# A fused attention and expert kernel: other places for register loads, counting matmuls and GpSimd work

**Profile.** One profiled execution on the slowest core, in us unless ns is written; L12 is line 12 of the kernel. 1 busy time (PEld: TensorE's weight loads), 2 busy tenths in 40 slices (PEclk: granted clock), 3 DMA queues, 4 the chain that ended last, 5 costly groups with the idle time before them and its releaser, 6 DMA issues.

```text
span 290.3 us, 7633 instructions
## 1 busy us (share of the span) xinstructions
PE 272.8 (94%) x2515; PEld 244.8 (84%) x2515; DVE 200.7 (69%) x664; ACT 165.8 (57%) x444; POOL 139.1 (48%) x259
## 2 busy tenths in 40 slices
PE   7899999999999999999999999999999999999960
PEld 3668898888888888987789999999798899889960
DVE  4578589999999999889879976874526444444530
ACT  3333457777677777776497656874547255524540
POOL 2426245777777775454688444432223233204330
PEclk9799999999999999999999999999999999999996
DMA  6999998010101555455232242411111112111220
GB/s 140 290 269 358 375 372 297 38 40 37 39 37 40 182 183 182 147 185 182 87 99 82 90 117 69 132 44 57 57 59 27 44 52 70 57 38 53 65 63 15
DMA packets 19853, 34.62 MB, mean 119 GB/s; under 512 B 2518, under 2 KB 14612, under 8 KB 19801
## 3 DMA queue, kind: packets, MB, share of 16 engines
q1 hardware_dynamic: 15513, 21.28, 23.0%
q0 software_dynamic: 4144, 12.62, 13.7%
q10 hardware_dynamic: 144, 0.07, 0.1%
HBM read 27.60 MB, written 6.75 MB: 118 GB/s over the span
## 4 chain that ended last, share of the span: by engine, by line
PE 78%; DVE 9%; POOL 4%; issue 3%; DMA 2%; SPq 1%; ACT 1%; DVEq 0%; POOLq 0%; ACTq 0%
PE pS L1823 20%; PE pB L1897 16%; PE pB L1599 11%; PE pT L1509 6%; PE pB L1619 6%; PE pA L1509 4%; PE pS L1553 3%; PE pA L1532 2%; PE pT L1532 2%; DMA cst<-in_consts_dram 2%; DVE mx L900 2%; PE pT L1629 2%; DVE Pb L908 1%; POOL zin L439 1%; PE pT L1848 1%
## 5 line engine op out<-in xcount | busy, mean ns | idle before, releaser
L1823 PE MATMUL pS<-znf,W1c 128*128 128x128 f32 x576 | 71.2, 277 | 0.0
L1823 PEld LDWEIGHTS pS<-znf,W1c 128*128 128x128 f32 x576 | 67.2, 192 | 3.1 <-issue 2.5
L1897 PE MATMUL pB<-W2p,hT 128*128 128x256 f32 x408 | 53.3, 285 | 0.1
L456 POOL DMA_INDIRECT out_dram<-yo,idxs x17 | 17.5, 1027 | 70.4 <-DVE yo L1303 67.4
L1897 PEld LDWEIGHTS pB<-W2p,hT 128*128 128x128 f32 x408 | 49.4, 189 | 1.7 <-issue 1.2
L1599 PEld LDWEIGHTS pB<-VB,PT 128*128 128x128 f32 (+1 forms) x320 | 38.1, 192 | 3.0 <-issue 3.0
L741 ACT ACTIVATE hA<-pS,b1s 128x128 f32<-128x128 f32 x72 | 20.5, 368 | 35.2 <-PE pS L1823 33.7
L1599 PE MATMUL pB<-VB,PT 128*128 128x51 f32 (+1 forms) x320 | 39.5, 272 | 0.8 <-DVE xs L930 0.3
L1275 DVE TENSOR_SCALAR hA<-pS,b1s 128x128 f32<-128x128 f32 x72 | 20.2, 344 | 24.8 <-PE pS L1823 24.8
L603 ACT ACTIVATE Pb<-Pb 128x616 f32<-128x616 f32 x32 | 23.0, 717 | 19.0 <-DVE Pb L908 19.0
L752 ACT ACTIVATE hT<-hA 128x512 fp32r<-128x512 f32 x36 | 23.1, 646 | 12.4 <-DVE hA L1275 11.8
(11 more groups left out here) (271 smaller groups left out, 498.7 us busy)
## 6 DMA issues: line engine op xcount, KB each, us to landing
W1s<-in_L_ffn_W_dram SPq DMA_DIRECT2D x8, 1024.0 KB, 10.8
W2s<-in_L_ffn_W_dram SPq DMA_DIRECT2D x8, 1024.0 KB, 11.7
rows_dram<-pay POOLq DMA_DIRECT2D x16, 260.0 KB, 2.4
xs<-in_x_dram SPq DMA_DIRECT2D x3, 512.0 KB, 7.2
W2s<-in_sel_dram SPq DMA_DIRECT2D x1, 385.0 KB
zin<-rows_dram,idxg POOLq DMA_INDIRECT x21, 3.5
out_dram<-yo,idxs POOLq DMA_INDIRECT x17, 2.7
W1s<-in_L_xattn_wk_dram SPq DMA_DIRECT2D x1, 256.0 KB, 3.2
```

Of the source, the lines that this page charges most:

```text
L1823: t = e.matmul(pS[:, 2 * (s % 2) + n, 128 * c:128 * c + 128], W1c[k][n][:, 128 * c:128 * c + 128], znf[s % 2][:, 128 * k:128 * k + 128], s ...
L1897: t = e.matmul(o, hT[s % 2][a][:, 128 * c:128 * c + 128], W2p[b_][c // 2][:, D * (c % 2):D * (c % 2) + D], start=False, stop=(c == 7 and a ...
```

**Old kernel.**

| what | value |
|---|---|
| time, median of 3 | 295.84 us (292.12 to 296.26) |
| the profiled execution | 292.12 us, span 290.3 us |
| granted clock of TensorE, mean | 0.984 |
| busy: PE, PEld, DVE, ACT, POOL | 94%, 84%, 69%, 57%, 48% |
| chain that ended last: PE, DVE, POOL, issue | 78%, 9%, 4%, 3% |

**Reference program.**

```python
x = x + tanh(g_xattn) * attention(layernorm(x), ctx, ctx, mask, wq, bq, wk, bk, wv, bv, wo, bo)   # 16 heads of 16, causal
# the experts, on xt = layernorm(x) of the new x
logits = xt @ Wr + br                      # [2048, 8]
gates  = max(softmax(logits)); idx = argmax(logits)
xn = layernorm_again(xt) * ln_g + ln_b
h  = relu(xn @ W1[idx] + b1[idx])          # 256 -> 1024
y  = (h @ W2[idx] + b2[idx]) * gates       # 1024 -> 256
x  = x + tanh(g_ffn) * y
```

**Modification.** On VectorE both registers of a slot (expert number, and whether it is new) are loaded ahead of the branch, for every slot; slot 0 loads only the first. `W2_lows(1)` goes from ahead of `low(1, 0)` to behind the row numbers `idxg[KA:NS]`. On TensorE `counts(2)` and `ranks(2)` go from between `hidden(1, 0)` with `transpose_z(2)` and `hidden(1, 1)` to ahead of `hidden(1, 0)`; the rest of that stretch is now `slot(0)`, which issues the same work. On GpSimd `gate(y - 1)` and `rstd2(z)` go ahead of `gather(2)`.

```diff
--- before.py
+++ after.py
@@ -411,8 +411,8 @@
                 e.tensor_scalar(pay[:, i % 3, 512:513], L3[:, 4:5], tg[:, 1:2], None, ALU.mult).then_inc(
                     g["pool_gate"], 1)
 
-            def store_row(i):
-                if i not in GATES_DVE:
+            def store_row(i, gate_too=True):
+                if i not in GATES_DVE and gate_too:
                     gate(i)
                 e.wait_ge(*gated(i))
                 e.wait_ge(g["act_z"], i + 1)
@@ -519,9 +519,10 @@
             gather(0)
             rstd2(y)
             gather(1)
+            gate(y - 1)
+            rstd2(z)
             gather(2)
-            rstd2(z)
-            store_row(y - 1)
+            store_row(y - 1, gate_too=False)
             e.wait_ge(g["pe_PV"], NT)
             gather(3)
             store_row(y)
@@ -1239,21 +1240,18 @@
                 if n - 3 in GATES_DVE:
                     gate(n - 3)
 
-            r_of, is_new = {}, {}
-
-            def expert(s):
-                return e.value_load(slot_e[0:1, s:s + 1], min_val=0, max_val=E - 1)
-
-            def new_expert(s):
-                is_new[s] = e.value_load(slot_new[0:1, s:s + 1], min_val=0, max_val=1)
+            r_of = {}
+
+            def regs(s):
+                r_of[s] = (e.value_load(slot_e[0:1, s:s + 1], min_val=0, max_val=E - 1),
+                           e.value_load(slot_new[0:1, s:s + 1], min_val=0, max_val=1) if s else None)
 
             def W1_copy(s, k, n):
                 e.tensor_copy(W1c[k][n][:, :],
-                              W1s[:, bass.ds(r_of[s] * 2048 + 1024 * k + 512 * n, 512)]).then_inc(g["dve_W1"], 1)
+                              W1s[:, bass.ds(r_of[s][0] * 2048 + 1024 * k + 512 * n, 512)]).then_inc(g["dve_W1"], 1)
 
             def W1_copies(s):
-                with e.If(is_new[s] > 0):
-                    r_of[s] = expert(s)
+                with e.If(r_of[s][1] > 0):
                     e.wait_ge(g["pe_h"], 2 * (s - 1) + 1)
                     W1_copy(s, 0, 0)
                     W1_copy(s, 1, 0)
@@ -1264,7 +1262,7 @@
 
             def W2_low(s, c):
                 e.wait_ge(g["act_W2h"], 4 * s + c + 1)
-                e.tensor_tensor(W2p[1][c][:, :], W2s[:, bass.ds(r_of[s] * 2048 + 512 * c, 512)], W2p[0][c][:, :],
+                e.tensor_tensor(W2p[1][c][:, :], W2s[:, bass.ds(r_of[s][0] * 2048 + 512 * c, 512)], W2p[0][c][:, :],
                                 ALU.subtract).then_inc(g["dve_W2l"], 1)
 
             def relu(s):
@@ -1315,8 +1312,7 @@
                 if s > 1:
                     W2_lows(s)
                 if s + 2 < NS:
-                    if s > 1:
-                        new_expert(s + 2)
+                    regs(s + 2)
                     W1_copies(s + 2)
                 if s + 1 < NS:
                     relu(s + 1)
@@ -1368,10 +1364,10 @@
             own.up()
             together(rank(1))
             e.wait_ge(g["dve_slot"], 1)
-            r_of[0] = expert(0)
+            regs(0)
             for x_ in range(E):
                 e.wait_ge(d_W[x_], 32)
-            new_expert(1)
+            regs(1)
             W1_copies(1)
             logits(z)
             together(router(z))
@@ -1383,7 +1379,7 @@
             W2_low(0, 3)
             low(0, 0)
             low(0, 1)
-            new_expert(2)
+            regs(2)
             W1_copies(2)
             more = rank(2)
             e.wait_ge(g["pe_rank"], 3)
@@ -1439,10 +1435,8 @@
                                 cv("t1")[:, i0:i1].unsqueeze(2).broadcast_to([128, i1 - i0, NK]),
                                 ALU.mult).then_inc(g["dve_R1"], 1)
             relu(1)
-            W2_lows(1)
             low(1, 0)
             low(1, 1)
-            new_expert(3)
             e.wait_ge(g["dve_own"], t_cs)
             e.tensor_reduce(ef[:, KA:NS], cs, AX.X, ALU.add).then_inc(g["dve_own"], 1)
             t_ef = own.up()
@@ -1450,6 +1444,7 @@
             e.tensor_copy(idt, ids[:, 1, :]).then_inc(g["dve_own"], 1)
             e.wait_ge(g["dve_own"], own.up())
             e.tensor_tensor(idxg[:, KA:NS], idt, ids[:, 0, :], ALU.add).then_inc(g["dve_idxg"], 1)
+            W2_lows(1)
             e.wait_ge(g["dve_own"], t_ef)
             e.tensor_scalar(slot_e[:, KA:NS], ef[:, KA:NS], float(E - 1), None, ALU.min)
             e.tensor_scalar(ef[:, KA:NS], ef[:, KA:NS], float(E - 1), None, ALU.min).then_inc(g["dve_own"], 1)
@@ -1965,12 +1960,9 @@
             hidden(0, 0)
             transpose_z(1)
             hidden(0, 1)
-            hidden(1, 0)
-            transpose_z(2)
             counts(2)
             ranks(2)
-            hidden(1, 1)
-            output(0, (0, 1))
+            slot(0)
             slot(1)
             rest_ids()
             slot(2)
```

**After the run.** The edit cost 0.95% of the run time.

| what | before | after |
|---|---|---|
| time, median of 20 | 295.42 us | 297.77 us |
| profiled execution | 292.12 us, span 290.3 us | 298.13 us, span 296.3 us |
| granted clock of TensorE, mean | 0.984 | 0.971 |
| from the last projection to output(1) | 18.69 us | 21.25 us |
| from the last projection to the last output | 132.33 us | 134.75 us |

The changed kernel takes 1.0095 times as long, 95% interval 1.0069 to 1.0119, which on 295.42 us is 2.8 us (2.0 to 3.5).

The account below looks back on a forecast made before the run. TensorE was taken to bound the kernel where the change acts. 295.84 us plus 3.5 us for the later output(1) gave 299.3 us, put at 299.0 us as loads may partly hide; range 295.0 to 301.5 us.

Parts of the forecast that it names:

- TensorE is full from there to the end, so a wait there is added to the end: TensorE from 148 us to the last slot: almost no gap, so any wait made there is added to the end.
- The count waits 1.7 us for the one-hot, half of it because of a third register load worth 0.8 us: Counting matmuls ahead of hidden(1, 0): TensorE reaches them at 152.2 us, the last tile's one-hot comes at 153.9 us.
- Output(1) is released by the late tick, 3.5 us later than before: Output(1) on TensorE: waits for W2_lows(1), now behind idxg, until about 167.3 us instead of starting at 163.77 us.
- the loads' exposed time: VectorE ahead of idxg: the two added register loads delay it by 1.4 us counted as exposed, to 167.0 us.
- The first wait is held within the second, so the two aren't added: TensorE up to output(1): the one-hot wait lies within output(1)'s 3.5 us delay, so only 3.5 us counts.
- The order of the same matmuls gives nothing back: TensorE around the moved counting: issuing the same matmuls in another order wins no time.
- Loads and GpSimd cost nothing elsewhere: Later slots: VectorE's idle time takes the extra loads; gather(2), some 3 us later, is covered by the later hidden(1, 0).
- The other side, VectorE no later and lost time won back further on: VectorE's chain: loads run behind queued work, earlier rstd2(z) feeds the router sooner, later slack returns lost time; 295.8 us.

**Why the prediction came out as it did.**

The change made the kernel slower by 2.8 us (ratio 1.0095, interval 1.0069 to 1.0119). The main cause is one moved line on VectorE: the tick that releases TensorE's output(1) is written behind the row numbers of the later slots, where it had stood ahead of two elementwise operations. Moved alone in the kernel before, it made it 1.0087 times as long (1.0048 to 1.0127), and TensorE waited 1.89 us for it. Put back alone in the changed kernel, it brought the ratio down to 1.0032 (0.9998 to 1.0067). A tick is a one-element memset that counts up the semaphore for which output(1) waits.

The prediction was slower by 3.2 us, 299.0 us; measured were 297.77 us. Point by point:

- *TensorE is full from there to the end, so a wait there is added to the end.* Right: from output(1) to the last output it took 113.64 us before and 113.50 us after, and 2.56 us lost by output(1) are 2.42 us at the last output. In the other profiles without a further wait or a fall of the clock behind output(1) that part took 113.24 to 113.78 us, so it is known to some 0.3 us.
- *The count waits 1.7 us for the one-hot, half of it because of a third register load worth 0.8 us.* Right in kind, a little too large. The wait was 1.47 us, and that load lengthened the idle stretch by 0.61 us (1.41 to 2.02). The 0.8 us had been read as the difference of two places in the program, of which the trace puts one down to a wait for TensorE. With the loads as before, the wait was 0.91 us.
- *Output(1) is released by the late tick, 3.5 us later than before.* The mechanism held, the size was too large: 2.56 us. The mis-sized term is the loads' exposed time, put at 1.4 us for two loads, of which the forecast took back only 0.3 us for loads that hide. With the loads alone put back as before, row numbers, tick and output(1) came 0.60 us sooner. The other parts of the change won 0.12 us, so the row numbers came only 0.48 us later than before. The second load stands behind two operations of 0.65 us that VectorE still had to do, and was exposed for 0.15 us: the next operation began 1.37 us after the first of the two, and 1.21 us after it with the loads as before. This fits what the Trainium skill (Perfetto Trace Analysis, Sequencer Loop) says, that engine instructions are pushed into a queue, while control instructions start executing in ucode.
- *The first wait is held within the second, so the two aren't added.* Right. With the counting put back alone, TensorE's stretch up to output(1) was 21.21 us against 21.25 us. In the kernel before, the moved tick alone cost 2.07 us of that stretch and the moved counting alone 0.70 us, but both together, with the loads as before, 1.96 us.
- *The order of the same matmuls gives nothing back.* Missed by a little. The counting moved alone waited 0.93 us, but cost 0.70 us at output(1) and 0.30 us at the last output, with a ratio of 1.0001 (0.9963 to 1.0039). The weight loads of output(0) had waited 0.26 us for VectorE before, and by coming later they no longer did: its matmuls took 3.01 instead of 3.36 us.
- *Loads and GpSimd cost nothing elsewhere.* Right for this kernel, as other waits cover them: gather(2) was issued 3.1 us later, and the transposes that need it didn't wait. With tick and counting both put back they show: waits of 0.35, 0.24 and 0.52 us on TensorE, 1.05 us in all at the last output, which the times can't tell from nothing (ratio 1.0001, 0.9958 to 1.0043).
- *The other side, VectorE no later and lost time won back further on.* It didn't happen: VectorE was 0.48 us later, and no slack lay between output(1) and the end. The register loads, and not the work that GpSimd did sooner, ended last ahead of the last router.

The granted clock differs between executions of one kernel and blurs the times. Those with a mean clock under 0.9775 had a mean time of 295.6 us before and 297.8 us after, those above it 293.8 and 296.3 us. That is 2.2 and 2.5 us, near the 2.42 us of the traces. Of 40 executions of the changed kernel 31 had the lower clock, and of 42 of the kernel before 17. Such a mix can explain the rest of the 2.8 us, but that is not shown, as the 42 are later ones than those of the first comparison. Whether the waits cause any of the mix stays open.

**What to carry to other kernels.**

Where one engine is full to the end, find for each moved wait or tick when its consumer comes to it. A tick written 0.3 us ahead of its consumer has at most that much room to move. Waits of one engine for another need not add: while a later release comes at its own time, earlier waits vanish in it; so take out the last one first. A register load costs most where the engine's queue has run empty, 0.61 us here, against 0.15 us behind two queued operations.

**What the hardware showed beside that.**

- A register load ahead of a branch on VectorE took 0.6 to 0.8 us where nothing was queued. At three such places of later slots whose expert is not new the idle stretch was 0.62 us each time before (one load), and 1.42, 1.23 and 1.25 us after (two loads); ahead of the last router it went from 1.41 to 2.02 us.
- With the tick moved alone, TensorE's granted clock fell behind the 1.89 us wait: 0.50, that is 1.2 GHz, from 170 to 172 us. A matmul of output(1) then took 415 ns in the median, and all 24 took 4.59 us instead of 3.09. After a wait of 1.85 us at the same place, with only the counting put back, it stayed at 1.00 and they took 3.08 us. That the wait made the clock fall is not shown: in that other kernel it also fell to 0.58 from 26 to 28 us, where TensorE had been busy for at least 1.81 of every 2 us from 18 us on.
- With the new order on GpSimd a small VectorE operation on 21 columns, a little ahead of the register loads of the last router, took 0.23 to 0.25 us in all five kernels that have it, and 0.45 us in the three that don't. In those three it ran while GpSimd issued a gather, and ended with it to 0.01 us. VectorE came to those register loads 0.15 us sooner with the new order. That GpSimd held it up is the likely reason, but no run tested it.
